# Frequency-domain mixer: three inverse contraction blocks in place of four, with the upper frequencies' products combined on DVE

### What is the reference?

```python
u = jax.nn.silu(x @ u_w + u_b)
v = jax.nn.silu(x @ v_w + v_b)
v = v.reshape(b, n, H, DH).transpose(0, 2, 1, 3)
...
coefs = jax.nn.relu(_srms(h_)) @ out_w + out_b
coefs = coefs.reshape(n, H, DH).transpose(1, 0, 2)
...
a = jnp.concatenate([zero, pos, zero], axis=1)
m = 2 * n
av = jnp.fft.rfft(a, m, axis=1)
xv = jnp.fft.rfft(v, m, axis=2)
tv = jnp.fft.irfft(av[None] * xv, m, axis=2)[:, :, :n, :]
out = tv.transpose(0, 2, 1, 3).reshape(b, n, H * DH)
out = u * out
return out @ o_w + o_b
```

### Which lines change?

The stacked block of the upper 55 frequencies gets a gap of nine zero rows, so that the real parts stand on partitions 0 to 54 and the imaginary parts on 64 to 118 (119 rows). DVE multiplies it as it stands by the real coefficients (`straight`), multiplies each part by the imaginary coefficients while writing it to the other part's partitions (`crossed`, two operations on 55 partitions), and adds both into y[2]; the sign is in the coefficients. The inverse contracts blocks of 110, 110 and 119 rows. Each half of the channels now takes ten DVE operations, and the inverse waits for `y_ready`, which the last addition sets. `crossed` is cleared once ahead of the loop. In the startup stage the coefficients' spectrum gets the same layout.

```diff
 FA = 110
+FB = N - FA
+FH = 64 + FB
 E = 8
...
         ob = r.sb("ob", [QP, C1])
-        fm = r.sb("fm", [QP, 2, 4 * FA])
+        fm = r.sb("fm", [QP, 2, 2 * FA + 2 * FH])
         hh = r.sb("hh", [Q0, 2, R])
...
                         act.wait_ge(sp_done, 4 * c + j + 1)
-                        nc.scalar.activation(spec[:, j, c * HC:(c + 1) * HC], pt[j][0:FA, 0:HC], ACT.Copy).then_inc(sp_free, 1)
+                        rows = FA if j < 2 else FH
+                        nc.scalar.activation(spec[0:rows, j, c * HC:(c + 1) * HC], pt[j][0:rows, 0:HC], ACT.Copy).then_inc(sp_free, 1)
                     deviation(2 + c)
...
                             pe.wait_ge(sp_free, j + 1)
+                        rows = FA if j < 2 else FH
+                        first = j * FA if j < 2 else 2 * FA + (j - 2) * FH
                         for q, (_, m) in enumerate(QT):
-                            last = nc.tensor.matmul(pt[j][0:FA, 0:HC], fm[0:m, q, j * FA:(j + 1) * FA],
+                            last = nc.tensor.matmul(pt[j][0:rows, 0:HC], fm[0:m, q, first:first + rows],
                                                     co[0:m, q, c * HC:(c + 1) * HC], start=(q == 0), stop=(q == 1))
...
         self.vb = self.buffer("vb", [QP, C1], spread(a["v_b"], QP))
-        self.fm = self.buffer("fm", [QP, 2, 3 * FA], a["dft"])
-        self.gm = self.buffer("gm", [FA, 4, N], a["idft"])
+        self.fm = self.buffer("fm", [QP, 2, 2 * FA + FH], a["dft"])
+        self.gm = self.buffer("gm", [FH, 3, N], a["idft"])
 
...
         m4 = r.sb("m4", [FA, HC])
-        y = r.sb("y", [FA, 4, C1])
+        straight = r.sb("straight", [FH, HC])
+        crossed = r.sb("crossed", [FH, HC])
+        y = r.sb("y", [FH, 3, C1])
         pv = [r.ps(f"pv{j}") for j in range(2)]
...
         pi = [r.ps(f"pi{j}") for j in range(2)]
+        cleared, = core.sems("cleared")
         (xs_ready, v_done, v_biased, v_ready, f_done, f_read, y_ready, u_done, u_ready, i_done, i_free) = core.sems(
...
                             for j in ((0, 1), (2,))[pair]:
+                                rows = FA if j < 2 else FH
                                 for q, (_, m) in enumerate(QT):
-                                    last = nc.tensor.matmul(pf[j + c * pair][0:FA, 0:HC], fm[0:m, q, j * FA:(j + 1) * FA],
+                                    last = nc.tensor.matmul(pf[j + c * pair][0:rows, 0:HC], fm[0:m, q, j * FA:j * FA + rows],
                                                             v[0:m, q, c * HC:(c + 1) * HC], start=(q == 0), stop=(q == 1))
...
                     for c in range(half * CT // 2, (half + 1) * CT // 2):
-                        pe.wait_ge(f_read, 4 * b + 2 * (c // 3) + 4)
+                        pe.wait_ge(y_ready, 2 * b + c // 3 + 1)
                         pe.wait_ge(i_free, CT * b + c + 1)
-                        for j in range(4):
-                            last = nc.tensor.matmul(pi[c % 2][:, 0:N], y[:, j, c * P:(c + 1) * P], gm[:, j, :],
-                                                    start=(j == 0), stop=(j == 3))
+                        for j in range(3):
+                            rows = FA if j < 2 else FH
+                            last = nc.tensor.matmul(pi[c % 2][:, 0:N], y[0:rows, j, c * P:(c + 1) * P], gm[0:rows, j, :],
+                                                    start=(j == 0), stop=(j == 2))
                         last.then_inc(i_done, 1)
...
                         dve.wait_ge(f_done, 4 * b + 2 * c + 1)
-                        nc.vector.tensor_tensor(m1[:, :], pf[0][0:FA, 0:HC], spec[:, 0, cs], ALU.mult)
-                        nc.vector.tensor_tensor(m2[:, :], pf[1][0:FA, 0:HC], spec[:, 1, cs], ALU.mult)
-                        nc.vector.tensor_tensor(m3[:, :], pf[1][0:FA, 0:HC], spec[:, 0, cs], ALU.mult)
-                        nc.vector.tensor_tensor(m4[:, :], pf[0][0:FA, 0:HC], spec[:, 1, cs], ALU.mult).then_inc(f_read, 1)
+                        nc.vector.tensor_tensor(m1[:, :], pf[0][0:FA, 0:HC], spec[0:FA, 0, cs], ALU.mult)
+                        nc.vector.tensor_tensor(m2[:, :], pf[1][0:FA, 0:HC], spec[0:FA, 1, cs], ALU.mult)
+                        nc.vector.tensor_tensor(m3[:, :], pf[1][0:FA, 0:HC], spec[0:FA, 0, cs], ALU.mult)
+                        nc.vector.tensor_tensor(m4[:, :], pf[0][0:FA, 0:HC], spec[0:FA, 1, cs], ALU.mult).then_inc(f_read, 1)
                         dve.wait_ge(f_read, 4 * b + 2 * c + 3)
-                        nc.vector.tensor_tensor(y[:, 0, cs], m1[:, :], m2[:, :], ALU.subtract)
-                        nc.vector.tensor_tensor(y[:, 1, cs], m3[:, :], m4[:, :], ALU.add).then_inc(y_ready, 1)
+                        nc.vector.tensor_tensor(y[0:FA, 0, cs], m1[:, :], m2[:, :], ALU.subtract)
+                        nc.vector.tensor_tensor(y[0:FA, 1, cs], m3[:, :], m4[:, :], ALU.add)
 
...
                         dve.wait_ge(f_done, 4 * b + 2 * c + 2)
-                        nc.vector.tensor_tensor(y[:, 2, cs], pf[2 + c][0:FA, 0:HC], spec[:, 2, cs], ALU.mult)
-                        nc.vector.tensor_tensor(y[:, 3, cs], pf[2 + c][0:FA, 0:HC], spec[:, 3, cs], ALU.mult).then_inc(f_read, 1)
+                        high = pf[2 + c]
+                        nc.vector.tensor_tensor(crossed[0:FB, :], high[64:FH, 0:HC], spec[64:FH, 3, cs], ALU.mult)
+                        nc.vector.tensor_tensor(crossed[64:FH, :], high[0:FB, 0:HC], spec[0:FB, 3, cs], ALU.mult)
+                        nc.vector.tensor_tensor(straight[:, :], high[0:FH, 0:HC], spec[:, 2, cs], ALU.mult).then_inc(f_read, 1)
+                        dve.wait_ge(f_read, 4 * b + 2 * c + 4)
+                        nc.vector.tensor_tensor(y[:, 2, cs], straight[:, :], crossed[:, :], ALU.add).then_inc(y_ready, 1)
                         dve.wait_ge(y_ready, 2 * b + c + 1)
...
 
+                nc.vector.memset(crossed[:, :], 0.0).then_inc(cleared, 1)
+                dve.wait_ge(cleared, 1)
                 dve.sem_inc(v_biased, 2)
...
     with Room(core, "mixer", phase=False) as r:
-        spec = r.sb("spec", [FA, 4, C1])
+        spec = r.sb("spec", [FH, 4, C1])
         mixer, project = MixerInputs(core, r), ProjectInputs(core, r, "project0", CT, "o_w", bias_name="o_b")
...
     re, im = co, -si
-    dft = [re[:, lo], im[:, lo], np.concatenate([re[:, hi], im[:, hi]], 1)]
-    dftc = [re[:, lo], im[:, lo], np.concatenate([re[:, hi], re[:, hi]], 1), np.concatenate([im[:, hi], im[:, hi]], 1)]
+
+    def apart(x, y, axis):
+
+        shape = [N, N]
+        shape[axis] = 64 - FB
+        return np.concatenate([x, np.zeros(shape), y], axis)
+
+    dft = [re[:, lo], im[:, lo], apart(re[:, hi], im[:, hi], 1)]
+    dftc = [re[:, lo], im[:, lo], apart(re[:, hi], re[:, hi], 1), apart(im[:, hi], -im[:, hi], 1)]
 
...
     ir, ii = co.T / N, -si.T / N
-    c["idft"] = np.stack([ir[lo], ii[lo], np.concatenate([ir[hi], ii[hi]]), np.concatenate([ii[hi], -ir[hi]])], 1)
+    c["idft"] = np.stack([np.concatenate([x, np.zeros((FH - len(x), N))]) for x in (ir[lo], ii[lo], apart(ir[hi], ii[hi], 0))], 1)
     pos = np.arange(N, dtype=np.float64)[:, None]
```

### Where does the old version spend its time?

The page is one execution under the profiler, slowest core; times in us unless marked ns, Lnnn a source line. Parts: engine busy times, 40 slices in busy tenths (PEclk is TensorE's granted clock), DMA queues, the critical chain, the costliest instruction groups (busy, mean ns, idle before and its releaser), DMA issues. The chain is left out here.

```text
span 2948.2 us, 56824 instructions
## 1 busy us (share of the span) xinstructions
PE 2574.8 (87%) x17892; PEld 2106.8 (71%) x17893; DVE 1383.1 (47%) x3645; ACT 969.3 (33%) x3003; POOL 539.0 (18%) x438
## 2 busy tenths in 40 slices
PE   5899999769999589998799989699995999997697
PEld 3566667659999556665788758599994777775596
DVE  5544444241111366663566650411114888886411
ACT  2211111113444223332222224143333666563232
POOL 2000002023333132320000000333331111110232
PEclk9999999859999799996799979699997999998598
DMA  5000000154322300000100020533222000001552
GB/s 138 5 0 0 0 0 0 40 166 122 66 36 34 69 1 2 2 2 2 44 0 0 2 56 0 169 94 95 36 35 59 1 0 0 0 0 40 158 152 60
DMA packets 84330, 124.33 MB, mean 42 GB/s; under 512 B 15247, under 2 KB 70430, under 8 KB 83700
## 3 DMA queue, kind: packets, MB, share of 16 engines
q1 hardware_dynamic: 60948, 93.51, 10.8%
q0 software_dynamic: 22640, 29.17, 5.9%
q10 hardware_dynamic: 640, 0.30, 0.1%
HBM read 94.14 MB, written 33.60 MB: 43 GB/s over the span
## 5 line engine op out<-in xcount | busy, mean ns | idle before, releaser
L2295 ACT ACTIVATE ffn_hid<-ffn_ph,ffn_b 128x128 f32<-128x128 f32 x872 | 320.2, 367 | 493.6 <-PE ffn_ph L2275 434.0
L2275 PEld LDWEIGHTS ffn_ph<-ffn_xbT,moe_w 128*128 128x128 f32 x3488 | 413.1, 195 | 11.1 <-issue 5.6
L2275 PE MATMUL ffn_ph<-ffn_xbT,moe_w 128*128 128x128 f32 x3488 | 414.1, 278 | 4.4 <-issue 3.1
L2282 PE MATMUL ffn_py<-moe_w,ffn_hid 128*128 128x256 f32 x1744 | 394.5, 379 | 0.0
L2282 PEld LDWEIGHTS ffn_py<-moe_w,ffn_hid 128*128 128x128 f32 x1744 | 322.9, 190 | 39.4
L2244 POOL DMA_INDIRECT hd_dram<-ffn_yb,ffn_put x109 | 173.4, 1591 | 338.8 <-DVE ffn_yb L2320 335.5
L1637 ACT ACTIVATE attn_pr<-attn_sc,attn_nb 82x165 f32<-82x165 f32 (+1 forms) x512 | 198.7, 389 | 23.0 <-PE attn_pt L1551 16.7
L2316 DVE TENSOR_TENSOR ffn_ya<-ffn_py,moe_b 128x256 f32<-128x256 f32 x109 | 46.3, 424 | 329.2 <-PE ffn_py L2282 329.2
L2308 DVE COPY ffn_xbT<-ffn_pt 128x256 f32<-128x256 f32 x112 | 47.5, 424 | 321.7 <-PE ffn_pt L2266 319.7
L2007 POOL TENSOR_TENSOR gates_values<-gates_hot,gates_idv 120x561 f32<-120x561 f32 x12 | 29.8, 2487 | 746.4 <-DVE gates_hot L2129 746.4
L2235 POOL DMA_INDIRECT ffn_xb<-xnd_dram,ffn_take x115 | 118.8, 1033 | 231.3 <-DVE ffn_take L2309 192.2
(11 more groups left out here) (313 smaller groups left out, 4355.6 us busy)
## 6 DMA issues: line engine op xcount, KB each, us to landing
moe_w<-in_W_dram SPq DMA_DIRECT2D x48, 1024.0 KB, 7.9
hd_dram<-h SPq DMA_DIRECT2D x3, 2640.0 KB, 15.1
xnd_dram<-rows_xn SPq DMA_DIRECT2D x3, 2640.0 KB, 15.1
moe_b<-in_b_dram SPq DMA_DIRECT2D x24, 128.0 KB, 8.4
h<-hd_dram SPq DMA_DIRECT2D x4, 720.0 KB, 7.0
out_dram<-hd_dram SPq DMA_DIRECT2D x1, 2640.0 KB, 10.0
h<-hd_dram SPq DMA_DIRECT2D x4, 600.0 KB, 11.7
ffn_xb<-xnd_dram,ffn_take POOLq DMA_INDIRECT x115, 2.8
```

The source lines that it names most:

```text
L2275: last = nc.tensor.matmul(ph[m % 4][:, 0:SB], w1[s][:, k, m * P:(m + 1) * P], xbT[:, k, :], start=(k == 0), stop=(k == KD - 1))
L2282: last = nc.tensor.matmul(py[:, 0:D], hid[:, m, :], w2[s][:, m, :], start=(m == 0), stop=(m == KF - 1))
L2295: nc.scalar.activation(hid[:, m, :], ph[m % 4][:, 0:SB], func, bias=b1[:, ds((WS * i + s) * KF + m, 1)]).then_inc(h_ready, 1)
```

### What were the times without the change?

| | us |
|---|---|
| kernel before, median of 3 runs | 2961.48 (2959.57 to 2961.83) |
| profiled execution, its own time | 2950.02 |
| profiled execution, span | 2948.2 |
| busy in the span: PE / PEld / DVE / ACT / POOL | 2574.8 / 2106.8 / 1383.1 / 969.3 / 539.0 |
| mixer's inverse (L803), first to last pass | 124.4 to 497.9 |

### What did the forecast say?

TensorE was taken to bound the mixer, busy 48.5 of 50 us. Saving 1.77 - 1.14 = 0.63 us in 15 looped elements, 9.5 us, plus about 0.1 in the last, gave about 10 us: 2951.5 us, range 2942 to 2960.

### Did it help?

New time over old: 1.0111, so slower.

| | us |
|---|---|
| kernel after, median of 4 runs | 2994.34 (2979.89 to 2996.77) |
| kernel before, 4 runs beside them | 2960.53 (2951.58 to 2961.83) |
| ratio, with 95% interval | 1.0111 [1.0073, 1.0149] |
| profiled execution after, span (before 2948.2) | 2991.1 |
| busy PE / PEld / DVE / ACT / POOL | 2592.5 / 2105.2 / 1424.6 / 970.4 / 539.2 |

The change makes the kernel 34 us slower; 10 us less had been forecast.

What follows compares the result with a forecast made beforehand.

Steps and rivals of the forecast that it cites:

- A dropped contraction block is worth 1.77 us an element on TensorE: Inverse transform: 12 of 48 passes a batch element are dropped at 0.148 us each, saving 1.77 us.
- TensorE will wait for the first gate: Inverse, third channel block: with both result buffers full, TensorE idles from 273.73 to about 274.87, 1.1 us an element.
- the length of DVE's chain of products: DVE, each column half: two more operations 0.47 us apart and one more wait, from 3.9 to about 5.0 us.
- The passes around a wait cost what they cost in a stream: Inverse: six passes a block at 0.148 us a pass; TensorE resumes about 0.13 us behind a gate.
- -0.63 was forecast: Each of 15 looped elements: saving 1.77 us less idle time 1.14 us, so 0.63 us shorter, 9.5 us together.
- TensorE's clock stays at its full level: Mixer: TensorE seen at full granted clock between 250 and 300 us; the sum holds no term for a change.
- The last element gains a little: Last element: four remaining blocks save 1.2 us, its gate comes 1.05 us later, about 0.1 us net gain.
- Stages behind the mixer are not touched: After the mixer: no term given; the whole gain of about 10 us was counted inside the mixer.
- the strongest danger: DVE operations across partitions take twice 0.55 us: chains 2.2 us longer, kernel about 2985 us; slower at all: chance 0.06.

Runs made afterwards that it cites:

- run 19: A count, not a label: the unchanged kernel before, executed 19 times, took 2946.6 to 2957.6 us in ten executions and 2972.5 to 2984.5 us in nine.

### Why was the prediction wrong?

The main cause: DVE's two extra operations for each half of the channels bring the first gate of the inverse so late that TensorE, which has two result buffers, stands idle for 1.69 us in each of the 15 looped batch elements where it waited for nothing before, and behind that idle time its clock fell in 8 of 15 elements. Of the 34 us this makes 21.1 in the mixer: 4 by the waits of the loop, 13.5 by the clock in the loop, 3.6 in the last element. About 13 us arose in later stages, and their cause is open. With a third result buffer and all else as changed, the kernel took 2941.4 us, 0.9965 [0.9939, 0.9992] of the kernel before, where the change alone takes 1.0111 [1.0073, 1.0149] of it. With the wait kept but its idle time filled with matmul passes, all looped elements took 24.80 us at full clock and the kernel 1.0007 [0.9974, 1.0041].

Point by point:

- **A dropped contraction block is worth 1.77 us an element on TensorE.** Held as a price, not as a gain. The second half of the inverse shrank by 0.84 us (3.38 to 2.54), 0.05 less than half of the forecast price. Putting the block back cost only 1.12 us an element, since in the first half DVE sets the end.
- **TensorE will wait for the first gate.** Right in kind: that the two buffers would be full and that the third channel block would wait was forecast. The size was not: 1.14 us forecast, 1.69 measured. The step that failed is the length of DVE's chain of products, put at 5.0 us. It is 5.3 us (273.68 to 279.00). Three of its ten operations start 0.57 us behind the one before, not 0.47, as their operands start on other partitions than those of their predecessor; with the partitions of two operations uncrossed one of the three fell back to 0.47 and the idle time to 1.48 us. Both chains of an element count: the second now starts when the first ends and no longer on TensorE's word, 0.4 us later against the start of the inverse than before (3.21 us ahead of it, not 3.60), and then takes 0.3 us more than forecast.
- **The passes around a wait cost what they cost in a stream.** Missed by about 0.3 us: the twelve passes ahead of the wait ended after 1.85 us, where in a stream the next pass starts after 1.69, and the six behind it took 0.95 us up to the next projection, where a stream takes 0.85. So the first half of the inverse, with its wait, went from 3.38 to 4.49 us. The sum of both halves is 1.11 - 0.84 = +0.27 us an element, where -0.63 was forecast: over 15 elements +4 us, not -9.5.
- **TensorE's clock stays at its full level.** This was taken for granted and named neither in the sum nor among the ways to the other side. It is the largest miss inside the mixer: 8 elements took 1.7 us more each, 13.5 us, most of it in the eight projection passes that follow the last channel block: 3.77 to 4.44 us and not 2.74. The Trainium skill, "TensorE: Matmul & The Clock Gate", "A second HAM failure mode: psum-queue depth-cycling", describes such a case: TensorE idles briefly between groups of matmuls as it cycles through its PSUM buffers, and its clock goes up and down between its two levels. The trace agrees (granted clock 1.00 for the passes behind one wait, 0.59 behind another), and filling the idle time took every fall in the loop away.
- **The last element gains a little.** Missed: a gate 1.05 us later was forecast, about paid for by the passes saved. From its first product to the projection it took 18.3 us, 3.6 more than before. The gate came 1.9 us later against the start of the inverse, with TensorE idle for 3.34 us ahead of it (0.88 before), and the 24 passes behind it took 6.41 us at a granted clock of 0.55. With the partitions of two operations uncrossed the same passes took 3.62 us at full clock, so 2.8 of the 3.6 us are the clock's.
- **Stages behind the mixer are not touched.** Their code is not, but their time is. The mixer explains 21.1 us; between the profiled executions the attention of layer 1 is 27.0 us longer, with equal work, its granted clock at 0.90 and not 0.99. In the medians, where the whole differs by 33.8 us, that leaves about 13 us for the stages behind the mixer. The kernel before, with 19.2 us of extra passes behind its mixer and nothing else, showed the same loss (334.1 us for that stage, 15 us of the total). The changed kernel with its fourth block put back, whose attention starts 1 us later, did not (307.1 us). Between executions of one kernel the time moves as much: the kernel before, run 19 times on one chip, took 2946.6 to 2957.6 us in ten executions at a mean granted clock of 0.913 to 0.917, and 2972.5 to 2984.5 us in nine at 0.902 to 0.907. So this share of the loss is not shown to come from the change, and why that stage's clock falls is not settled.

What was forecast as the strongest danger, operations across partitions at twice 0.55 us, did not come: each takes 0.56 us. What the partitions cost is 0.1 us at the start of each of three operations of a chain.

How long the idle time must be for the clock to fall was not sought. At 1.48 us an element it held in two kernels, the changed one with uncrossed operations and the one before with five added DVE operations; at 1.69 us, in the changed one, it fell in 8 of 15 elements of the one profiled execution. The length does not decide alone: in the last element, which waits longer, it fell behind 3.34 us (as changed), 2.78 us (fourth block put back) and 1.85 us (idle time partly filled), and held behind 3.14 us (partitions uncrossed) and 2.49 us (third buffer). That the idle time is needed in the loop is shown by the filled one and by the third buffer. That 1.69 us would be enough in the kernel before was not tried.

### What carries over to other kernels?

When work moves from TensorE to an engine that feeds it through a short ring of buffers, follow the buffer that comes free last: DVE was busy for only half of the time before, and its chain still set the end once it had grown by 1.4 us. A saving on TensorE counts only as far as nothing else ends the stage, and one more buffer turned this loss into a gain of 0.35% (95% interval 0.1 to 0.6). An idle stretch of TensorE under 2 us can cost twice, by itself and by the clock behind it: after a change compare the durations of equal passes, not only the waits. Before a longer stage far behind the change is put down to it, see how much the unchanged kernel moves between its own executions: here as much as the change cost in the mixer.

### What did the hardware show that had not been expected?

- TensorE's clock fell to its lower level behind idle stretches of 1.69 us, in 8 of 15 elements, and eight passes of 384 columns behind them took up to 4.44 us and not 2.74. In two other kernels with 1.48 us it held in every looped element; yet it also held behind single stretches of 3.14 and 2.49 us and fell behind one of 1.85.
- Back-to-back DVE operations of 0.55 us start 0.47 us apart if their operands start on the same partitions as those of the instruction before, and 0.56 to 0.57 us apart if one does not.
- A DVE operation on 55 partitions that reads from partition 64 and writes to 0 takes 0.56 us, as much as one on 110 partitions in place.
- A stage 500 us behind the change, with the same instructions, took 307 us in one kernel's profiled execution and 334 us in another's, at granted clocks of 0.99 and 0.90.
- One unchanged kernel on one core took 2947 to 2958 us in ten executions and 2973 to 2985 us in nine, at mean granted clocks of 0.913 to 0.917 and 0.902 to 0.907.
